# Half of the transfers of turned attention weights issued on ScalarE's queue

### What does this kernel compute?

```
q, k, v = heads(ln(x) @ Wq), heads(ln(x) @ Wk), heads(ln(x) @ Wv)
attn = softmax(q @ k.T + bias)                 # 8 x 16 x 512 x 512
x = x + merge(attn @ v) @ Wo
topv, topi = top_k(logits(ln(x)), 4); w = softmax(topv)
x = x + sum over the 4 of w * (gelu(ln(x) @ w1.T + b1) @ w2.T + b2)
```

### Which lines change?

The eight transfers of a pair with k = 2 and 3 leave SyncE's loop. ScalarE issues them in the next step, two at each of four places: behind the first and the second exponential and behind the first and the second copy of `weights_t`. Ahead of the first it waits for the same semaphores as SyncE does. Sizes, number and semaphore of the transfers stay.

```
+        def move_piece(eng, par, a, k):
+
+            eng.dma_start(pt_d[k * BK:(k + 1) * BK, par, :, a].rearrange("c v j h r -> c v (j h r)"),
+                          turned[a * BK:(a + 1) * BK, par, :, k].rearrange("c v j h r -> c v (j h r)"))\
+                .then_inc(pt_sent[par], 16)
...
                 for a in range(TC):
-                    for k in range(TC):
-                        sp.dma_start(pt_d[k * BK:(k + 1) * BK, par, :, a].rearrange("c v j h r -> c v (j h r)"),
-                                     turned[a * BK:(a + 1) * BK, par, :, k].rearrange("c v j h r -> c v (j h r)"))\
-                            .then_inc(pt_sent[par], 16)
+                    for k in range(TC // 2):
+                        move_piece(sp, par, a, k)
...
+            def move_pieces(b, i, a):
+
+                n = b * NPR + i
+                if n < 1:
+                    return
+                if a == 0:
+                    act.wait_ge(tr_rdy, 4 * n + 4)
+                    if n >= 2:
+                        act.wait_ge(c_rdy, n - 1)
+                for k in range(TC // 2, TC):
+                    move_piece(act, n % 2, a, k)
...
                 exps(b, i, 0, 0)
+                move_pieces(*one, 0)
                 exps(b, i, 0, 1)
+                move_pieces(*one, 1)
                 if exists(one[0]):
                     weights_t(*one, 2, 0)
+                move_pieces(*one, 2)
                 exps(b, i, 1, 0)
                 if exists(one[0]):
                     weights_t(*one, 2, 1)
+                move_pieces(*one, 3)
                 exps(b, i, 1, 1)
```

### Where does the old version spend its time?

How to read it: one execution, slowest core, us unless ns; L and a number is a source line. 1 busy time by engine, 2 the same in 40 slices (tenths; PEclk the granted TensorE clock), 3 DMA queues, 4 the chain that set the end, 5 groups by cost and what they waited for, 6 DMA issues and landing times.

```text
span 1188.6 us, 27682 instructions
## 1 busy us (share of the span) xinstructions
PE 1084.9 (91%) x8509; PEld 870.5 (73%) x8510; DVE 834.9 (70%) x2568; ACT 839.4 (71%) x2050; POOL 683.6 (58%) x890
## 2 busy tenths in 40 slices
PE   9898999999998988989898888999969999999994
PEld 4676676667666666766676666767649999999994
DVE  6777787778776776877787777777735544456775
ACT  5787677777776676778777866777746767667662
POOL 4554454665565467556656654665664677755563
PEclk9999999999998999999999999999989999999998
DMA  7344333333343344334334433446672442324552
GB/s 209 73 94 106 87 79 83 92 87 77 90 98 77 79 98 98 83 85 98 88 80 97 97 87 79 97 114 161 187 218 60 124 115 86 88 76 145 154 169 63
DMA packets 125425, 124.10 MB, mean 104 GB/s; under 512 B 24952, under 2 KB 114560, under 8 KB 125296
## 3 DMA queue, kind: packets, MB, share of 16 engines
q1 hardware_dynamic: 116144, 105.66, 36.8%
q0 software_dynamic: 9152, 16.88, 4.4%
HBM read 36.16 MB, written 23.22 MB: 50 GB/s over the span
## 4 chain that ended last, share of the span: by engine, by line
PE 38%; SPq 27%; DVE 19%; issue 6%; DMA 6%; POOL 2%; ACT 1%; DVEq 0%; POOLq 0%; ACTq 0%
SPq L686 26%; PE bank L1494 12%; DVE shared L1043 7%; PE bank L1403 7%; PE bank L1334 5%; DMA pt_d<-turned 5%; DVE turned L1066 4%; PE bank L1481 3%; PE bank L1483 3%; PE bank L1482 3%; DVE q_lo L1026 2%; POOL shared L819 2%; PE bank L1469 1%; DVE k_lo L1021 1%; DVE stats L386 1%
## 5 line engine op out<-in xcount | busy, mean ns | idle before, releaser
L819 POOL TENSOR_SCALAR shared<-shared,rinv 128x512 f32<-128x512 f32 x512 | 350.1, 695 | 321.6 <-DVE rinv L1049 319.7
L1043 DVE CUSTOM_DVE_ANT_0 shared<-bank,shared 128x512 f32<-128x512 f32 x512 | 330.0, 682 | 172.3 <-issue 107.0
L887 ACT ACTIVATE shared<-shared,nmax 128x512 f32<-128x512 f32 x512 | 368.4, 732 | 75.8 <-DVE nmax L1043 75.8
L854 POOL DMA_INDIRECT y_dram<-yb,home x158 | 161.7, 1023 | 99.5 <-issue 47.2
L1403 PE MATMUL bank<-pt_d,v_sb 128*64 128x256 f32 x1008 | 143.1, 433 | 71.0 <-DMA pt_d<-turned 71.0
L379 POOL DMA_INDIRECT xs_dram<-copies,slot x128 | 134.6, 1052 | 61.9 <-issue 48.6
L1403 PEld LDWEIGHTS bank<-pt_d,v_sb 128*64 128x64 f32 x1008 | 77.8, 154 | 122.3 <-DMA pt_d<-turned 84.4
L1066 DVE STREAM_TRANSPOSE turned<-shared 128x512 f32<-128x512 f32 x248 | 160.9, 687 | 8.7 <-issue 8.7
L893 ACT ACTIVATE pt_e<-bank 128x512 f32<-128x512 f32 x256 | 144.8, 594 | 20.1 <-PE bank L1348 19.9
L1494 PE MATMUL bank<-late,act_h 128*128 x1264 | 154.3, 275 | 1.6 <-ACT act_h L919 0.9
L1494 PEld LDWEIGHTS bank<-late,act_h 128*128 128x128 f32 x1264 | 148.1, 192 | 2.2 <-issue 2.2
(11 more groups left out here) (154 smaller groups left out, 1885.6 us busy)
## 6 DMA issues: line engine op xcount, KB each, us to landing
pt_d<-turned SPq DMA_DIRECT2D x992, 64.0 KB
xb<-xs_dram SPq DMA_DIRECT2D x79, 129.0 KB, 2.2
late<-in_experts SPq DMA_DIRECT2D x16, 514.0 KB
late<-y_dram SPq DMA_DIRECT2D x32, 256.0 KB, 4.5
shared<-roll_dram SPq DMA_DIRECT2D x4, 768.0 KB, 8.8
y_dram<-yb,home POOLq DMA_INDIRECT x158
xs_dram<-pad_sb SPq DMA_DIRECT2D x17, 129.0 KB, 2.5
x_all<-in_x SPq DMA_DIRECT2D x8, 256.0 KB, 3.1
```

The lines of the kernel that those rows point to most:

```text
L819: pool.tensor_scalar(tile, tile, rinv[:, 2 * v + hh:2 * v + hh + 1], 1.0, ALU.mult, ALU.mult)\
L854: pool.indirect_dma_start(y_dram, bass.IndirectOffsetOnAxis(ap=home[:, j, c:c + 1], axis=0), yb[:, j, c, :], None, bounds_check=last_row, ...
L887: act.activation(prob[:, v, hh, :], prob[:, v, hh, :], ACT.Exp, bias=nmax[:, n:n + 1], scale=-1.0, accum_out=rsum[:, n:n + 1]).then_inc(ex ...
L1043: dve.tensor_tensor_reduce(prob[:, v, hh, :], score_bank(v, hh)[:], strips[:, 2 * i + hh, v * P:v * P + S], -1.0, BIG, ALU.add, ALU.min, n ...
```

### How long did it take before?

| | before |
|---|---|
| median of 3 runs | 1193.79 us (1192.58 to 1199.86) |
| profiled execution | 1190.39 us, span 1188.6 us |
| TensorE busy | 1084.9 us (91%) |
| ScalarE busy | 839.4 us (71%) |
| VectorE busy | 834.9 us (70%) |
| GpSimd busy | 683.6 us (58%) |
| chain that ended last | TensorE 38%, SyncE's queue 27% (26% of it line 686), VectorE 19%, DMA 6%, ScalarE 1% |

### Faster or slower?

Slower: a run takes 0.68% more time than it did.

The change takes 1199.34 us (median), before 1193.79 us: a ratio of 1.0068, 95% interval 1.0042 to 1.0094. It is a little slower: by 5.6 us between the medians, about 8 us by the ratio; the forecast was 40 us. The two profiled executions differ by 14 us in span, 1188.6 against 1202.6 us, so their traces show somewhat more than the medians.

What follows compares the result with a forecast made beforehand. Pairs were taken as bound in turns by SyncE's transfers and ScalarE's copies: 2.0 us lost, 1.15 gained, 0.85 x 62 = 53 us slower, cut to 40 by routing work: 1234 us, range 1140 to 1340 us.

Steps and rivals of the forecast that it cites:

- The direction, slower: Whole kernel: 40 us slower, 1234 us; chance 0.57 of slower by over 1%, 0.13 within 1%, 0.30 faster by over 1%.
- taking away the wait gains at most 1.15 us a pair: TensorE before the turned-tile sum: halving SyncE's issues to 5.2 us removes its 71 us wait for transfers, 1.15 us a pair.
- an issue costs ScalarE what it costs SyncE: ScalarE's instruction stream: eight issues a pair at SyncE's price, 0.65 us each, take 5.2 us.
- the two queues take turns: SyncE's and ScalarE's issues: alternating queues would make 5 us slip, above 1300 us; no separate chance given.
- what doesn't fit beside an activation delays the copies by 2.4 us, of which 2.0 us a pair are lost: ScalarE's copies: eight issues of 5.2 us, partly beside four instructions of about 0.7 us, net 2.4 us delay, 2.0 lost.
- 0.4 us of slack: ScalarE's copies, pairs that did not wait for transfers: 0.4 us of the 2.4 us delay costs nothing.
- routing work on TensorE would hide part of the delay: TensorE in some pairs: routing work covers part of the copies' delay, cutting the loss from 53 to 40 us.

### Why was the prediction wrong: the gain was taken too small?

The forecast set 1.15 us a pair gained on SyncE's side against 2.0 us lost on ScalarE's. The direction, slower, came out, and both sides were the right ones; the size didn't: 40 us were forecast, about 8 us were measured. That the sign came out was partly luck, since the two sides nearly cancel.

**The main cause of the result** is that two changes of about 100 us cancel. Eight transfers instead of sixteen on SyncE are worth 100 us: with the other eight left out altogether, so that half of the turned weights are stale, the kernel took 1090.68 us against 1190.70 before. The other eight, issued among ScalarE's exponentials and copies, cost 109 us, from 1090.68 to the 1199.34 us of the change (as ratios to the kernel before: 0.9148 and 1.0068). TensorE's wait for transfers fell from 71.0 to 6.8 us, and its wait for ScalarE's copies came to 68.6 us in the stretch from 100 to 870 us (0.5 us before, over the whole span).

**Step that failed: taking away the wait gains at most 1.15 us a pair.** That was TensorE's idle time of 71 us before the sums over the turned tile, over 62 pairs. Measured, the pairs went from 850.5 us (36.5 to 887.0) to 751.5 us (37.0 to 788.5) without ScalarE's transfers: 1.60 us a pair, with half of the bytes gone too. With all bytes moved, twelve transfers issued by SyncE and four by ScalarE, they took 767.0 us (34.4 to 801.4): 1.35 us a pair, with 10.5 us of waiting left and what the four cost ScalarE paid. So idle time was no upper bound. The rest is in the speed at which TensorE came back from some of the waits. Its timeline in the kernel before, 356 to 372 us:

```profile
356.58 1.95 PE L1387 MATMUL bank<-pt_e,v_sb 128*64 128x256 f32 x16
361.89 3.68 PE L1403 MATMUL bank<-pt_d,v_sb 128*64 128x256 f32 x16 [3.37 <-DMA pt_d<-turned]
...
366.10 0.63 PE L1334 MATMUL bank<-k_lo,q_hi 64*128 64x512 f32 x2
...
369.03 0.40 PE L1334 MATMUL bank<-k_lo,q_hi 64*128 64x512 f32 x2
```

and the busy times of the engines by window (first the length, then TensorE, weight load, VectorE, ScalarE, GpSimd; then granted clock, DMA share, GB/s):

```profile
361.50:366.00 4.50, 4.11 (x18) 2.21 (x20) 0.00 (x0) 0.38 (x1) 2.48 (x4) 0.50 0.51 117
...
370.00:374.00 4.00, 4.00 (x34) 3.81 (x33) 3.14 (x10) 3.71 (x9) 2.41 (x3) 1.00 0.27 66
```

The same view from 40 to 880 us, of the kernel before, of the change, and of the kernel without ScalarE's transfers:

```profile
40.00:880.00 840.00, 762.22 (x5840) 567.58 (x5836) 632.55 (x1992) 618.18 (x1508) 476.15 (x662) 0.97 0.42 100
```

```profile
40.00:880.00 840.00, 757.60 (x5731) 544.53 (x5729) 636.62 (x1958) 620.33 (x1478) 462.47 (x642) 0.98 0.40 95
```

```profile
40.00:880.00 840.00, 829.69 (x6647) 649.29 (x6644) 680.80 (x2139) 682.33 (x1662) 537.76 (x725) 1.00 0.30 75
```

TensorE had stood for 3.37 us. From 361.5 to 366 us it was granted 0.50, the lower level of 1.2 GHz, and the weighted sum took 3.68 us, where the other half, of the same size, took 1.95 just before the wait; the scores behind it took 0.63 us for two matmuls and later 0.40. From 370 us on the clock was 1.00, the upper level of 2.4 GHz. Around this wait of 3.37 us, 1.7 us more were thus lost in the sum alone. Not every wait had this: of the 35 waits for transfers before, 14 (1.3 to 3.4 us long) were followed by a sum of 2.7 to 3.7 us, and the other 21, of up to 2.9 us, by one of 1.95 us. Without ScalarE's transfers none of these waits is left, and over 40 to 880 us the granted clock was 1.00 instead of 0.97. An estimate from that: 0.03 x 840 = 25 us, which with the 71 us of idle time makes 96 of the 99 us between the two pair totals. In the change itself the clock was 0.98: six of the new waits for ScalarE's copies were followed by a sum of 2.8 to 3.6 us. The clock stood in the profile before, and the forecast left it out.

**Step that held: an issue costs ScalarE what it costs SyncE.** 617 ns against 597 in the median, 667 against 628 on the mean, with both queues issuing in the same stretch. That the two queues take turns, which would have made it over 1300 us, did not come true.

**Step that held: what doesn't fit beside an activation delays the copies by 2.4 us, of which 2.0 us a pair are lost.** Measured, the last copy ended 7.65 us behind the first exponential of its step instead of 5.28 (means of 60 pairs), 2.37 us later, and (866.3 - 751.5) / 62 = 1.85 us a pair were lost, the transfers' bytes included. The 0.4 us of slack between the two forecast figures rested on no row; 0.5 us came of it. With four issues on ScalarE, one behind each of four activations, the kernel took 1105.40 us; with the same four in twos behind two of them, 1122.16 us. One issue of 0.6 us behind an activation of 0.6 to 0.73 us is nearly free (the copies end 0.25 us later with four of them); a second one is paid, unless a second activation stands beside it. So the loss was sized well, and 1.85 - 1.60 = 0.25 us a pair remain in the profiled executions, where 0.85 had been forecast.

**Step that didn't hold: routing work on TensorE would hide part of the delay.** For this 13 of 53 us had been taken off. Among the lines that wait for the copies is work of that kind: the transposes for the routing waited 8.6 us and those of the next batch's tokens 7.4 us. In the program they wait for the same count of copies (`pt_cp`) as the weighted sum does, so they can't cover them.

**Bytes.** With eight issues of 2 KB instead of 64 KB on ScalarE the kernel took 1171.14 us. Of the 109 us that ScalarE's part costs, about 80 thus stay with small transfers; the other 28 go with the bytes. The issues are a little shorter on the mean with small transfers (623 against 667 ns) and the copies end 0.37 us earlier, an estimate of 0.37 x 62 = 23 us; no run separates this from a later landing.

The Trainium skill, "DMA: Bandwidth & Descriptors", section "Issuing engines are not separate DMA queues", says that issuing from several engines saves only the sequencer's time, usually small relative to the transfer. Of a single transfer the trace roughly agrees: an issue took 0.60 us, and the last transfer of a pair landed 2.04 us after its issue began. For a train of transfers it turns round: the sixteen issues of that pair took 11.1 us (407.67 to 418.73 us in the kernel before), far longer than the last landing. The Trainium skill's "Perfetto Trace Analysis", section "DMA Optimizations", says that balancing over the engines that can issue may help when descriptor generation is the bottleneck, that is, when the issuing engine looks busy rather than the transfers. The runs agree, at 1105.40 us with twelve on SyncE and four on ScalarE, and show a condition: at eight and eight the other engine's own work pays.

### What carries over to other kernels?

Moving issues from an idle engine to a busy one is a trade between a queue and that engine's instruction stream: count how many fit beside the instructions already there, and move only so many. Here one issue behind each of four activations gave 7%, and two behind each gave nothing. And where TensorE waits for microseconds, look at the clock granted after the waits before taking the idle time as all that can be won.

### What did the runs show that was not expected?

- A wait of 3.37 us ahead of a sum of sixteen matmuls was followed by a stretch at half clock, in which the sum took 3.68 instead of 1.95 us. Of the 35 waits for transfers, 14 had such a sum behind them; the length of the wait alone doesn't tell which, for one of 1.3 us had it and one of 2.9 us had not.
- The length of an issue by ScalarE hardly depends on the bytes: 611 ns for 2 KB, 617 ns for 64 KB in the median, 623 and 667 ns on the mean.
- The profile named VectorE's maximum for idle time of ScalarE that its own issue caused (0.55 us at 412.41): the queue's rows beside the engine's show it.
